# Attention scores of a graph network, four items at a time in four column groups

### Which function is being tuned?

```python
xl = (x @ Wl).reshape(n, H, C)                     # H, C = 4, 64
xr = (x @ Wr).reshape(n, H, C)
e = leaky_relu(xl[src] + xr[dst], 0.2)
logits = einsum('ehc,hc->eh', e, att)
m = segment_max(logits, dst)
ex = exp(logits - m[dst])
alpha = ex / (segment_sum(ex, dst)[dst] + 1e-16)
out = segment_sum(xl[src] * alpha[:, :, None], dst).reshape(n, H * C) + b
```

### What does the change do?

Four items are scored at a time. The score matmul of item 4k + a has 32 output columns instead of 128 and writes output partitions 32a to 32a + 31, one of four column groups of TensorE; within it, row 4h + k belongs to head h. The rows of the logits are thus in the order (item mod 4, head, item div 4) in the first two layers, with 16 of each 32 rows used there. The flags, the linear part, the ends of the chunks, the maxima and the exponentials follow that order. The relu outputs stay until four are there, in five slots instead of four, and TensorE waits for a relu before it writes the PSUM slot that the relu reads. Flags come in 16 transfers of 4 rows each instead of 4 of 16 rows. The third layer keeps its order; VectorE's operations on the logits cover 128 partitions in all layers.

```diff
+Q = 4
+K4 = GI // Q
+ATT0 = K4 - 1
...
-        reluT = sb("reluT", [P, 4, D])
+        reluT = sb("reluT", [P, 5, D])
...
-        attpad = sb("attpad", [P, 2, WIN])
+        attpad = sb("attpad", [P, 2, P // Q + ATT0])
...
+        def by_turn(ap, H):
+
+            return ap.rearrange("p (a h k) -> p a h k", a=Q, h=8)[:, :, 0:H, :]
+
+        def heads_first(row):
+
+            return row.rearrange("o (a h k) -> o h k a", a=Q, h=8)[:, 0:4]
+
+        def in_turns(ap):
+
+            return ap.rearrange("o h (k a) -> o h k a", a=Q)
+
+        def relu_slot(i):
+
+            return reluT[:, 4 if i % (2 * Q) == Q else i % Q, :]
...
+                        of_group = flag_dram[bass.ds(k0, GI), :].rearrange("(k a) f -> a k f", a=Q)
+                        for a in range(Q):
+                            for h in range(H):
+                                at_h = a * (P // Q) + h * K4
+                                sp.dma_start(flags[at_h:at_h + K4, b].rearrange("p f e -> p (f e)"), of_group[a]).then_inc(flags_in[b], 16)
...
-                            nc.scalar.activation(reluT[:, i % 4, :], z_slot(i), ACT.Relu).then_inc(relu_done, 1)
+                            nc.scalar.activation(relu_slot(i), z_slot(i), ACT.Relu).then_inc(relu_done, 1)
...
+                        if l < 2 and i % Q != 1 and (second or i >= 2):
+                            pe.wait_ge(relu_done, up(relu_done))
...
-                    def score(i):
+                    def scores(k, more):
+
+                        pe.wait_ge(relu_done, up(relu_done, more))
                         for q in range(2):
-                            nc.tensor.matmul(pL[:, 0:P], attpad[:, q, GI - 1 - i:9 * GI - 1 - i],
-                                             reluT[:, i % 4, q * P:(q + 1) * P], start=(i == 0 and q == 0), stop=False)
+                            for a in range(Q):
+                                nc.tensor.matmul(pL[a * (P // Q):(a + 1) * (P // Q), 0:P], attpad[:, q, ATT0 - k:ATT0 - k + P // Q],
+                                                 relu_slot(Q * k + a)[:, q * P:(q + 1) * P], start=(k == 0 and q == 0), stop=False)
...
                             if l < 2:
-                                pe.wait_ge(relu_done, up(relu_done))
-                                score(GI - 1)
+                                scores(K4 - 1, 1 if first else 2)
...
-                        if first and l < 2 and i > 0:
-                            if second and i == 1:
+                        if first and l < 2 and i > 0 and i % Q == 0:
+                            if second and i == Q:
                                 pe.wait_ge(logits_copied, up(logits_copied))
-                            pe.wait_ge(relu_done, up(relu_done))
-                            score(i - 1)
+                            scores(i // Q - 1, 1)
...
-                HG = H * GI
+                HG = P
...
-                            dve.wait_ge(flags_in[c], up(flags_in[c], 16 * 3 * H))
+                            dve.wait_ge(flags_in[c], up(flags_in[c], 16 * (3 * H if l == 2 else (Q + 2) * H)))
...
+                            for r, row in enumerate((by_head(Fout)[:, :, 0:GI], by_head(Bout)[:, :, 1:GI + 1])):
+                                if l == 2:
+                                    ins = v.tensor_copy(carry_in[0:1, r, :].rearrange("o (h k) -> o h k", h=H), row)
+                                else:
+                                    ins = v.tensor_copy(heads_first(carry_in[0:1, r, :]), in_turns(row))
+                            ins.then_inc(carry_ready, 1)
```

More of the change, by code:

```diff
@@ L401, in att_column @@
         def att_column(q):
-            return attpad[:, q, GI - 1:GI - 1 + 4 * GI].rearrange("p (h i) -> p h i", i=GI)[:, :, 0]
+            return attpad[:, q, ATT0:ATT0 + 4 * K4].rearrange("p (h k) -> p h k", k=K4)[:, :, 0]
         def z_slot(i):
@@ L445, in attention_blocks @@
                         r, q = h % 2, h // 2
-                        sp.dma_start(attpad[r * 64:(r + 1) * 64, q, GI - 1 + GI * h:GI + GI * h],
+                        sp.dma_start(attpad[r * 64:(r + 1) * 64, q, ATT0 + K4 * h:ATT0 + 1 + K4 * h],
                                      att[h:h + 1, :].rearrange("o c -> c o")).then_inc(att_in, 16)
@@ L510, in body @@
                         take(sp, (flags_free, 1))
-                    for h in range(H):
-                        sp.dma_start(flags[h * GI:(h + 1) * GI, b].rearrange("p f e -> p (f e)"),
-                                     flag_dram[bass.ds(k0, GI), :]).then_inc(flags_in[b], 16)
+                    if l == 2:
+                        for h in range(H):
+                            sp.dma_start(flags[h * GI:(h + 1) * GI, b].rearrange("p f e -> p (f e)"),
+                                         flag_dram[bass.ds(k0, GI), :]).then_inc(flags_in[b], 16)
+                    else:
+                        of_group = flag_dram[bass.ds(k0, GI), :].rearrange("(k a) f -> a k f", a=Q)
+                        for a in range(Q):
+                            for h in range(H):
+                                at_h = a * (P // Q) + h * K4
+                                sp.dma_start(flags[at_h:at_h + K4, b].rearrange("p f e -> p (f e)"), of_group[a]).then_inc(flags_in[b], 16)
                     with nc.allow_non_contiguous_dma(reason="one flag of each chunk, for each head"):
@@ L782, in linear @@
                 def linear(r):
-                    nc.scalar.activation(per_h(lin, 8), G[:, r, :, D:ROW], ACT.Copy).then_inc(lin_ready, 1)
+                    if l == 2:
+                        nc.scalar.activation(per_h(lin, 8), G[:, r, :, D:ROW], ACT.Copy).then_inc(lin_ready, 1)
+                    else:
+                        nc.scalar.activation(by_turn(lin[:], 8), G[:, r, :, D:ROW].rearrange("p (k a) h -> p a h k", a=Q), ACT.Copy).then_inc(lin_ready, 1)
                 up, settle, state = tally()
@@ L806, in body @@
                             for r in range(2):
-                                ends = pM[0:1, r * P:r * P + GI * H].rearrange("o (h k) -> o h k", h=H)
-                                to = end_row[0:1, r, 0:H * (GI + 1)].rearrange("o (h k) -> o h k", h=H)
-                                ins = nc.scalar.activation(to[:, :, 1 - r:GI + 1 - r], ends, ACT.Copy)
+                                ends = pM[0:1, r * P:(r + 1) * P]
+                                to = end_row[0:1, r, 0:H * (GI + 1)].rearrange("o (h k) -> o h k", h=H)[:, :, 1 - r:GI + 1 - r]
+                                if l == 2:
+                                    ins = nc.scalar.activation(to, ends.rearrange("o (h k) -> o h k", h=H), ACT.Copy)
+                                else:
+                                    ins = nc.scalar.activation(in_turns(to), heads_first(ends), ACT.Copy)
                             ins.then_inc(rows_ready, 1)
@@ L813, in body @@
                             act.wait_ge(dif_turned, up(dif_turned))
-                            nc.scalar.activation(G[:, c, :, D:D + H], per_h(pM[:, P:2 * P], H), ACT.Exp).then_inc(ex_ready, 1)
+                            if l == 2:
+                                nc.scalar.activation(G[:, c, :, D:ROW], per_h(pM[:, P:2 * P], H), ACT.Exp).then_inc(ex_ready, 1)
+                            else:
+                                nc.scalar.activation(G[:, c, :, D:D + H].rearrange("p (k a) h -> p a h k", a=Q), by_turn(pM[:, P:2 * P], H),
+                                                     ACT.Exp).then_inc(ex_ready, 1)
                             nc.scalar.activation(me[:], pM[:, 0:P], ACT.Copy).then_inc(m_ready, 1)
@@ L1461, in body @@
                             linked()
-                            v.tensor_copy(carry_in[0:1, 0, 0:HG].rearrange("o (h k) -> o h k", h=H), by_head(Fout)[:, :, 0:GI])
-                            v.tensor_copy(carry_in[0:1, 1, 0:HG].rearrange("o (h k) -> o h k", h=H), by_head(Bout)[:, :, 1:GI + 1]).then_inc(carry_ready, 1)
+                            for r, row in enumerate((by_head(Fout)[:, :, 0:GI], by_head(Bout)[:, :, 1:GI + 1])):
+                                if l == 2:
+                                    ins = v.tensor_copy(carry_in[0:1, r, :].rearrange("o (h k) -> o h k", h=H), row)
+                                else:
+                                    ins = v.tensor_copy(heads_first(carry_in[0:1, r, :]), in_turns(row))
+                            ins.then_inc(carry_ready, 1)
                         if second and s == 2:
@@ L1474, in body @@
                             dve.wait_ge(m_ready, up(m_ready))
-                            mh = me[:, 0:HG].rearrange("p (h i) -> p h i", h=H)
-                            link(v.tensor_tensor(fr[0:1, 0, 0:H], by_head(end_row[:, 0])[:, :, 0], mh[0:1, :, 0], ALU.subtract))
+                            top = me[0:1, :].rearrange("o (h i) -> o h i", h=8)[:, :, 0] if l == 2 else heads_first(me[0:1, :])[:, :, 0, 0]
+                            link(v.tensor_tensor(fr[0:1, 0, 0:H], by_head(end_row[:, 0])[:, :, 0], top, ALU.subtract))
```

(6 more changed lines are left out.)

### What does the profiler show before the change?

One profiled execution on the slowest core, in us unless ns is written; L12 is line 12 of the kernel. 1 busy time (PEld: TensorE's weight loads), 2 busy tenths in 40 slices (PEclk: granted clock), 3 DMA queues, 4 the chain that ended last, 5 costly groups with the idle time before them and its releaser, 6 DMA issues. The chain is left out here.

```text
span 5244.9 us, 118423 instructions
## 1 busy us (share of the span) xinstructions
PE 4147.6 (79%) x31817; PEld 3386.2 (65%) x31818; DVE 3214.0 (61%) x8109; ACT 1230.2 (23%) x4200; POOL 2690.5 (51%) x2965
## 2 busy tenths in 40 slices
PE   3689999999999896999998999977466666666665
PEld 2577777777777675787787877765344444444444
DVE  4546666666666753666666666675466666666666
ACT  1422222222222362222222222224000000000002
POOL 2645555555555114555555555533555565555550
PEclk9899999999999898999999999989678787788779
DMA  2333333333333123333333333325333333333433
GB/s 66 116 82 101 96 102 101 98 100 98 101 101 98 47 70 92 96 102 101 97 102 97 102 100 96 102 70 179 102 105 105 107 106 108 109 107 102 108 102 103
DMA packets 333892, 520.97 MB, mean 99 GB/s; under 512 B 152887, under 2 KB 219617, under 8 KB 333809
## 3 DMA queue, kind: packets, MB, share of 16 engines
q0 software_dynamic: 120320, 338.39, 24.0%
q1 hardware_dynamic: 213489, 181.58, 12.4%
HBM read 484.14 MB, written 35.46 MB: 99 GB/s over the span
## 5 line engine op out<-in xcount | busy, mean ns | idle before, releaser
L647 POOL DMA_INDIRECT gathered<-table,idx x2496 | 2497.5, 1001 | 1982.6 <-POOLq L354 1287.7
L1059 PE MATMUL pS<-gathered,Dm 128*128 128x264 f32 x4992 | 1748.9, 436 | 319.3 <-DVE gathered L1439 191.5
L1418 DVE TENSOR_TENSOR acc_mem<-acc_mem,pS 128x264 f32 x2496 | 1057.7, 424 | 538.4 <-PE pS L1059 177.4
L1013 PE MATMUL pL<-reluT,attpad 128*128 128x128 f32 x6656 | 1059.2, 282 | 246.2 <-ACT reluT L803 161.3
L1059 PEld LDWEIGHTS pS<-gathered,Dm 128*128 128x128 f32 x4992 | 829.2, 208 | 399.1 <-DVE gathered L1439 225.9
L1013 PEld LDWEIGHTS pL<-reluT,attpad 128*128 128x128 f32 x6656 | 889.2, 194 | 297.8 <-ACT reluT L803 169.1
L803 ACT ACTIVATE reluT<-pZ 128x256 f32<-128x256 f32 x1664 | 625.7, 383 | 1925.3 <-PE pZ L1008 1432.9
L1002 PE MATMUL pZ<-DT,x 128*128 128x128 bf16 x9984 | 1044.1, 220 | 8.9 <-DVE DT L1383 8.9
L1002 PEld LDWEIGHTS pZ<-DT,x 128*128 x9984 | 858.1, 99 | 296.6 <-issue 22.7
L1008 PE MATMUL pZ<-ident,gathered 128*128 128x128 f32 x3328 | 936.1, 281 | 10.4 <-DMA gathered<-table,idx 10.4
L1439 DVE TENSOR_TENSOR gathered<-gathered 128x512 f32<-128x512 f32 x1248 | 856.3, 686 | 0.0
(11 more groups left out here) (217 smaller groups left out, 3313.3 us busy)
## 6 DMA issues: line engine op xcount, KB each, us to landing
DT<-rel_dram SPq DMA_DIRECT2D x156, 512.0 KB
gathered<-table,idx POOLq DMA_INDIRECT x2496
flags<-flag_dram SPq DMA_DIRECT2D x832, 32.0 KB
span_row<-flag_dram SPq DMA_DIRECT2D x1664, 0.1 KB
table<-xls SPq DMA_DIRECT2D x147, 132.0 KB, 2.0
gathered<-table SPq DMA_DIRECT2D x98, 132.0 KB, 2.1
gathered<-in_x SPq DMA_DIRECT2D x98, 128.0 KB, 2.1
hx_dram<-gathered SPq DMA_DIRECT2D x49, 128.0 KB, 1.7
```

The source lines that it names most:

```text
L647: nc.gpsimd.indirect_dma_start(out=G[:, b, i, :], out_offset=None, in_=tab[l], in_offset=bass.IndirectOffsetOnAxis(ap=idx[:, b, i:i + 1], ...
L1013: nc.tensor.matmul(pL[:, 0:P], attpad[:, q, GI - 1 - i:9 * GI - 1 - i], reluT[:, i % 4, q * P:(q + 1) * P], start=(i == 0 and q == 0), sto ...
L1059: nc.tensor.matmul(pS[:, i % 4, 0:ROW], Dm[:, i % 8, :], G[:, at[0], at[1], :], start=True, stop=True).then_inc(seg_done, 1)
L1418: link(v.tensor_tensor(acc_at(n), acc_at(n), pS[:, n % 4, 0:ROW], ALU.add))
```

### What were the times without the change?

| | before |
|---|---|
| time, median of 3 | 5241.96 us |
| time of the profiled execution | 5246.77 us |
| its span | 5244.9 us |
| TensorE (PE) busy | 4147.6 us, 79% |
| VectorE (DVE) busy | 3214.0 us, 61% |
| ScalarE (ACT) busy | 1230.2 us, 23% |
| GpSimd (POOL) busy | 2690.5 us, 51% |
| score matmuls (L1013), 6656 records | 1059.2 us busy |
| weighted sums (L1059), 4992 records | 1748.9 us busy |
| mean granted TensorE clock | 0.917 |

### What did the forecast say?

The prediction took TensorE to bound the first two layers' edge stages: 3.4 us saved per group, times 2 x 52 groups, is 350 us, giving 4890 us, with 4760 to 5050 us holding it 8 times in 10.

### What happened to the run time?

Run time stayed within half a per cent, up by 0.3%.

The change made the kernel slightly slower: 5258.63 us (median of 27 runs) against 5243.17 us before (27 runs), ratio 1.003, 95% interval 1.002 to 1.0039. 350 us less than before had been forecast.

A forecast was written before the change was run, and what follows sets the result against it.

The forecast's parts named there:

- TensorE sets the pace: Edge stages of the first two layers: TensorE bounds the pace, an item every 1.46 us, 0.45 us of it score records.
- Four strips side by side: Score matmuls, first two layers: four items overlap in 0.45 to 1.0 us instead of 1.8 us.
- The rival: Score matmuls: strips run in turn, mode switches drain the array, 125 us more, 5365 us; slower by over 0.2%: 0.05.
- Not all of it is collected: Groups of the first two layers: VectorE's 16.8 us, GpSimd's 16 us and softmax exchange waits limit the saving to 3.4 us.
- The last layer as a warning: Last layer: without scores still 27.6 us per group, TensorE busy 68%, so a faster TensorE meets other waits.
- The added flag transfers lie off the path: Flag loading, first two layers: twelve more transfers per group, loaded a group ahead, do not lengthen the path.
- The gain: First two layers: a group falls to about 25.0 us, 3.4 us saved, times 2 x 52 groups, 350 us.

The follow-up runs named there:

- run 59: Not a run: part of the sentence that gathers run 59% and 56% of the time, in the kernel after and the kernel before.

### Why was the prediction wrong?

**The main cause.** In the first two layers the gathers that GpSimd issues hold the pace, and not TensorE's work, which is what the change made smaller. With the gathers of these layers left out, the kernel after the change took 4653.7 us and the kernel before it 4940.1 us, where the full kernel before took 5232.3 us on the same chip. With the gathers in place, leaving out three quarters of the score matmuls brought the kernel before from 5319.1 to 5303.9 us, 0.3%: a group of 16 items takes 28.4 us with all scores, 28.7 us with a quarter of them (on a slower chip) and 28.8 us with the packed ones. What matters is that a gather is issued, not what it moves: gathers of 4 KB instead of 135 KB left the kernel after at 5242.6 us beside 5242.8 us of the full kernel before, and gathers of 16 rows instead of 128 at 5275.0 us. A wait of TensorE on a register's value went away together with the gathers; put back alone it left the kernel after at 4681.9 us, beside 5314.4 us of the full kernel before, so it is not the cause.

The link between the two engines is read from the traces and not isolated by a run. TensorE waits for ScalarE's relus, and the relus wait for TensorE's own signal that an item is ready, which can come up to 4 us late. Such waits of ScalarE add up to 5.6 us per group in the kernel before and 5.7 us in the kernel after, and to nothing in either kernel without its gathers.

**Step by step.**

- *"TensorE sets the pace": wrong, and this is the step that failed.* The prediction took it from 89% busy time and a good stretch with items 1.46 us apart. But 16 x 1.46 is 23.4 us, and a group took 28.4 us. The 5 us between were not asked for. Without gathers the kernel before needs 25.6 us per group, with TensorE 98% busy; that is what TensorE's work takes. So only 2.2 of the 5 us were TensorE's own, and 2.8 us were not. With three quarters of the scores gone the group stayed at 28.7 us: the limit that the gathers set lay at the old pace already, and nothing taken off TensorE could be collected.
- *Four strips side by side: right, and in the better half of its range.* Four items took 0.65 us from the first record's start to the last one's end, and 0.57 us to the next matmul, instead of 1.78 us; the prediction had 0.45 to 1.0 us. That takes 4.8 us per group off TensorE. The Trainium skill, page "TensorEngine Tiling (Array Packing)", section "Theoretical Speedup", gives up to 4 times for dimensions up to 32; here 1.78 / 0.57 is 3.1 times, by the starts in the traces before and after. The rival, strips one after another and a costly change of mode, did not come about; the kernel ended slower, as that rival had it, but not for its reason.
- *Not all of it is collected: right in kind, wrong in size.* The prediction kept 3.4 us of the saving per group; there was none, the group went from 28.4 to 28.8 us. It counted GpSimd's work as 0.99 us per gather, 16 us per group, and took the rest of 28 us as slack. But GpSimd and TensorE wait for each other: a gather needs a slot that TensorE has freed, and TensorE's signals are what comes late. In the kernel after, GpSimd issues up to four gathers back to back, 1.24 us or more from one to the next, and then pauses, 1.7 us in the mean. If a pause is an idle time of over 1.1 us, 156 of 232 such runs in layer 1 are of exactly four. In the kernel before, only 44 of 221 are.
- *The last layer as a warning: the right row, read too weakly.* It has no scores and far less TensorE work, and still took 27.6 us per group. It also has the same 16 gathers per group. The prediction used it only to trim the gain. Whether the last layer is held by the same cause was not tried.
- *The added flag transfers lie off the path: right.* With the flags in four transfers again instead of 16 the kernel stayed 0.8% over the kernel before, and item 12 as late as ever.
- *The gain exists, but behind another limit.* Without gathers the difference between the two kernels is 286 us, 2.9 us per group; the prediction had 350 us and 3.4 us. So its sum fits a kernel in which TensorE does set the pace, and this one is not such a kernel.

**What is open.** The runs do not show by what path gathers delay TensorE's signals, nor whether it is their issue or their completion that does. Ends of matmuls are modelled, so it cannot be told whether the matmul ended late or only its signal. A gather that runs is not enough for a late signal. In layer 1 of the kernel after, 215 of 401 signals that came on time (the relu within 0.4 us of the transpose's start) came while a gather ran. Of 76 late ones (ScalarE idle and over 1 us behind) 56 came while none ran, in the kernel before 64 of 102, while gathers run 59% and 56% of the time; so that signals come when GpSimd pauses is a tendency and not a rule. Why items 12 and 13 are hit most after the change, and items 1 and 14 before it, is not known. The Trainium skill, page "SBUF — State Buffer", section "Who interferes with whom", names the port pair that VectorE and GpSimd share as the only point of contention among the engines. That section is about ports and says nothing of signals, so it gives no path for what is seen here: with and without gathers the arrival of TensorE's signals differs by 3.2 us in the mean at item 12. Where the last 0.3% come from is open too: the granted clock in layer 1 is 0.94 instead of 0.97 and batches stand before the matmuls of the softmax exchange, but neither was tried alone in a way that could show 0.3%.

With batches of the same order over the full width of the array, the kernel took 7.5% more than the kernel before, 407 us or 3.9 us per group. With the batches in column groups (and four flag transfers, on the same chip) it took 0.8% more. So taking work off TensorE does not shorten the group, but putting the scores together costs time, and the column groups give nearly all of that back.

### What carries over to other kernels?

Busy time of 89% is not a proof of what sets the pace. Add up the work of the busiest engine over one period and ask what fills the rest; here it was 5 of 28.4 us. A stage elsewhere in the same kernel that lacks the work to be removed and runs at the same period says that something else holds both.

Before work is taken off an engine, leave most of it out in one run: that costs a line, and it told here that even three quarters of the scores were worth 0.3%. Then leave out the suspected pacer in both kernels; the difference tells what the change is worth once the pacer is gone. Compare such runs with a partner on the same chip: here chips differ by up to 1.7%, more than the effect that was looked for.

When an engine issues many small indirect gathers, look at when other engines' signals arrive (the time from a producer's start to its consumer's) and not only at its own busy time.

### What did the runs show of the hardware that was not expected?

- Some of TensorE's signals come late in a stage in which GpSimd issues indirect gathers, and none in the same stage without them. The usual time from the start of an item's last transpose to the start of its relu is 0.31 us; with gathers it is 3.6 us in the mean at item 12 of the kernel after, without them 0.31 us at every item but item 0. By what path is not shown.
- The delay does not depend on the size of the gather: 128 rows of 1056 bytes, 128 rows of 32 bytes and 16 rows of 1056 bytes leave item 12 late by 3.2 us each and give 28.8, 28.8 and 28.9 us per group.
- A gather costs GpSimd about the same whatever it fetches: 1.05 us in the mean for 128 full rows, 1.05 us for 128 short ones, 0.98 us for 16 full ones. Eight times fewer rows save 0.07 us.
- Of the score matmuls with 32 output columns in four column groups, four records start 7 ns apart, and the next four about 0.11 us after them. The 16 records of four items, which held TensorE for 1.78 us over the full width (4 x 0.45), hold it for 0.57 us.
